# The last attention phase of a hybrid network: projections in one block, one ring of three product banks, maxima five units ahead, and full-array products without a reader

## Chip, cores and metric

One core of a Trainium2 chip. The metric is the device time of one execution in microseconds; lower is better.

## The reference

Eight layers in a row, each `x = x + layer(layernorm(x))` on x of 4 sequences, 512 tokens, 128 features: a selective scan, mixtures of experts with SwiGLU or ReLU, attentions. The change is in the seventh (phase 6), a causal attention with 16 heads of 8 features:

```python
q, k, v = x @ Wq, x @ Wk, x @ Wv          # 128 -> 16 heads x 8
scores = q @ k^T * 8 ** -0.5, later keys masked
attn = softmax(scores) @ v
out = attn @ Wo + bo
```

## The kernel before

All phases are written by hand for each engine, one program per engine, with semaphores between. Features lie on the partitions, tokens along the columns. Phase 6 (`causal_pe`, `causal_act`, `causal_pool`, `causal_dve`, `causal_sp`, L1672 to L1949) goes over 16 groups G: sequence b = G // 4 and four heads each, one head in 32 partitions. Of these 32, 24 hold q or k in three half-precision parts of 8, and one row of q carries the negative row maximum, against a one in k. A group has four units t, one for each tile of 128 keys: unit t has the scores of keys 128t to 128t+127 against the queries from 128t to 511, w = 512 - 128t columns.

The order on each engine:

- `project(i)` (L1681): the q (even i) or k (odd i) of a group, single precision, 128x128 weights times 512 columns, two instructions. ScalarE's `high(i)` (L1793, L1795) rounds it to half precision in `c_h`, VectorE's `parts(i)` (L1893) makes the three parts in `c_q` or `c_k`. Four of them stand ahead of the loop; the others are done in the loop in units 0 and 1, for the group two ahead, all through bank 7 (`MISC_BANK`).
- `maxima(G, t, j)` (L1697 on TensorE, L1880 on VectorE): the scores of query tile t against 128(t+1) keys for head j, with 32 rows, and the negative row maximum of them into `c_nm`. The 16 of the next group are spread over the units of this one. They alternate between banks 4 and 5: product n waits until maximum n - 2 is read.
- `rows(G)` (L1704) turns the 16 columns of maxima into rows once the last is there (identity as the moving side); VectorE's `add_rows` (L1888) adds them to q, giving `c_qm`. The scores of unit 0 wait for that.
- `scores(G, t, pair)` (L1717): two heads into banks 0, 1 or 2, 3; ScalarE's exponential (L1803) of both heads at once; GpSimd zeroes the later keys (L1858); `values` (L1730), single precision, four heads side by side into bank 6, two units later.
- After the fourth `values` of a group ScalarE copies the sums to `c_u` (`unnormalised`, L1810) in unit 2 of the next group, ahead of its exponentials; the `values` of unit 0 wait for that copy. SP sends `c_u` to memory (L1942) and reads it back in another layout in eight transfers (L1948, L1949). Once in four groups come the reciprocals (L1815, L1817), the product with them on GpSimd (L1848), the output projection (`project_out`, L1739) and the residual (L1905); and the value projection of the next sequence (L1686, read by L1899).

The phase starts with a layernorm (L177 to L200, L1871) and the next phase waits for the last residual.

## Time and profile before

| | us |
|---|---|
| median of 3 runs | 1824.5 (1812.26 to 1825.84) |
| profiled execution | 1820.38 |
| its span | 1818.6 |
| TensorE busy | 1337.1 (74%) |
| VectorE busy | 1054.3 (58%) |
| ScalarE busy | 884.1 (49%) |
| GpSimd busy | 887.9 (49%) |
| mean granted TensorE clock | 0.83 of 2.4 GHz |

The span is the time from the first to the last instruction of the profiled execution; busy time is the sum over an engine's own instructions. The profile puts instructions by line of the kernel. PE is TensorE and PEld its weight loads, DVE VectorE, ACT ScalarE, POOL GpSimd, SP the engine that issues transfers. "Idle" and "waits" name the engine and line that released the waiting one. The granted clock is 1.00 at 2.4 GHz and 0.50 at 1.2 GHz. Phase 6 has its projections from 1334.7 us on and its last value product at 1631.1 us.

### The profile page before, as it was taken

The numbers are of one execution on the slowest core, as the hardware profiler recorded it, in microseconds if no ns is written. First come the engines' busy times: TensorE is split into PE (matmuls) and PEld (weight loads), VectorE is DVE, ScalarE is ACT, GpSimd is POOL, SyncE is SP. The second block draws the span as 40 slices with busy tenths as digits, with TensorE's granted clock in tenths as the row PEclk, the third lists the DMA queues.
The fourth block names the chain that finished last, engine by engine and source line by source line (L and its number), as shares of the span: only waits on it lengthen the run. The fifth ranks groups of instructions, "written<-read, shape, count | busy, mean of one in ns | idle before, by whom it ended". The sixth has DMA issues, their size and how long they took to land.

```text
span 1818.6 us, 26333 instructions
## 1 busy us (share of the span) xinstructions
PE 1337.1 (74%) x8496; PEld 646.0 (36%) x8496; DVE 1054.3 (58%) x1936; ACT 884.1 (49%) x1625; POOL 887.9 (49%) x734
## 2 busy tenths in 40 slices
PE   3666552978999999999719767709878877764396
PEld 1112131873223222232308743408732122113286
DVE  5988972755766657664437654535455455535253
ACT  5766431545665656655405425408533444443283
POOL 3777834642756657667065560165611122123584
PEclk8898865988999999999859988959975567766599
DMA  9999012239998000000212210012200000110223
GB/s 259 122 155 79 0 58 59 74 98 189 86 180 3 1 1 1 1 1 1 94 57 71 60 42 0 6 57 77 85 9 17 19 25 20 27 32 19 59 79 100
DMA packets 237532, 105.63 MB, mean 58 GB/s; under 512 B 107618, under 2 KB 229090, under 8 KB 236388
## 3 DMA queue, kind: packets, MB, share of 16 engines
q1 hardware_dynamic: 227428, 83.45, 31.6%
q0 software_dynamic: 9984, 20.60, 3.4%
q8 instruction: 74, 1.21, 0.3%
q14 instruction: 46, 0.38, 0.1%
HBM read 35.79 MB, written 68.21 MB: 57 GB/s over the span
## 4 chain that ended last, share of the span: by engine, by line
PE 59%; DVE 13%; POOL 10%; issue 9%; ACT 4%; DMA 3%; SPq 1%; POOLq 0%; ACTq 0%; DVEq 0%
PE P L480 12%; PE P L1255 7%; POOL s_slots L1047 5%; PE P L1239 5%; POOL WK L365 4%; DVE WK L1880 3%; PE P L1730 3%; PE P L1681 3%; PE P L896 2%; PE P L1697 2%; PE P L1214 2%; PE P L1242 2%; PE P L917 2%; PE P L895 2%; PE P L897 2%
## 5 line engine op out<-in xcount | busy, mean ns | idle before, releaser
L1053 POOL DMA_INDIRECT s_outs<-WK x184 | 208.8, 1135 | 153.6 <-ACT WK L969 117.9
L1390 POOL TENSOR_TENSOR WK<-WK 128x1024 f32<-128x1024 f32 x96 | 234.9, 2447 | 49.5 <-ACT WK L1340 49.1
L1430 DVE TENSOR_REDUCE y<-P 128x2 f16<-128x1024 f32 x128 | 157.3, 1229 | 121.9 <-PE P L1214 121.9
L1047 POOL DMA_INDIRECT s_slots<-WK x128 | 125.5, 980 | 110.7 <-DVE WK L788 74.2
L480 PE MATMUL P<-WK,w_hl 128*128 128x256 f16 (+1 forms) x1380 | 174.3, 281 | 3.7 <-issue 1.0
L1858 POOL TENSOR_SCALAR_AFFINE_SELECT WK<-WK 128x256 f32<-128x256 f32 x128 | 51.8, 408 | 243.6 <-ACT WK L1803 241.7
L1340 ACT ACTIVATE WK<-P 128x512 f32<-128x512 f32 x256 | 138.9, 595 | 61.3 <-PE P L1242 60.8
L365 POOL TENSOR_TENSOR WK<-WK 128x512 f32<-128x512 f32 x64 | 129.8, 2030 | 52.7 <-DVE WK L407 45.0
L1803 ACT ACTIVATE WK<-P 128x1024 f32<-128x1024 f32 (+3 forms) x128 | 84.1, 706 | 134.3 <-PE P L1717 133.6
L480 PEld LDWEIGHTS P<-WK,w_hl 128*128 (+1 forms) x1380 | 133.7, 106 | 30.3 <-issue 13.1
L1880 DVE CUSTOM_DVE_ANT_0 WK<-P,WK 128x128 bf16<-128x128 f32 (+3 forms) x256 | 114.8, 488 | 50.8 <-PE P L1697 47.4
L852 PE MATMUL P<-ident_h,WK 128*128 128x128 f16 x368 | 38.1, 230 | 142.6 <-DMA WK<-s_slots 141.1
L1255 PE MATMUL P<-WK 128*64 128x512 f32 x512 | 138.1, 618 | 0.2 <-ACT WK L1340 0.2
L304 PE MATMUL P<-WK,ident_sb 128*128 128x512 f32 x128 | 81.3, 727 | 76.1 <-DVE WK L423 76.1
L1013 DVE CAST WK<-WK 128x768 f16<-128x768 f32 (+1 forms) x92 | 63.2, 687 | 124.5 <-ACT WK L958 98.0
L895 PE MATMUL P<-w_hl,WK 128*128 (+1 forms) x644 | 123.7, 221 | 9.1 <-DVE WK L1015 9.1
L934 ACT ACTIVATE WK<-P 128x512 f16<-128x512 f32 x92 | 54.6, 594 | 147.8 <-PE P L852 147.8
L896 PE MATMUL P<-w_hl,WK 128*128 (+1 forms) x644 | 124.8, 221 | 0.1
L897 PE MATMUL P<-w_hl,WK 128*128 (+1 forms) x644 | 123.3, 219 | 0.0
L1697 PE MATMUL P<-WK 32*128 32x128 f16 (+3 forms) x256 | 74.8, 391 | 50.1 <-DVE WK L1880 47.8
L969 ACT ACTIVATE WK<-P,WK 128x128 f32<-128x128 f32 x184 | 62.6, 366 | 95.4 <-PE P L897 67.7
L1424 DVE TENSOR_TENSOR WK<-WK 128x512 f16<-128x512 f32 x64 | 105.9, 1655 | 5.1 <-POOL WK L1380 5.0
(262 smaller groups left out, 2858.7 us busy)
## 6 DMA issues: line engine op xcount, KB each, us to landing
s_slots<-blank SPq DMA_DIRECT2D x4, 10270.0 KB, 74.5
WK<-s_slots SPq DMA_DIRECT2D x92, 130.0 KB
WK<-s_outs SPq DMA_DIRECT2D x32, 256.0 KB, 5.0
c_bounce<-WK SPq DMA_DIRECT2D x16, 256.0 KB, 2.0
s_outs<-WK POOLq DMA_INDIRECT x184
s_slots<-WK POOLq DMA_INDIRECT x128, 2.3
raw<-in_f_up SPq DMA_DIRECT2D x1, 2048.0 KB, 7.5
raw<-in_f_down SPq DMA_DIRECT2D x1, 2048.0 KB, 11.9
```

What stands on the lines that cost most here:

```text
L365: nc.gpsimd.tensor_tensor(m_bx[:, n % 2, :], m_u[:, n % 2, :], m_r[:, n % 4, :], ALU.mult).then_inc(m_bx_ready, 1)
L480: ins = nc.tensor.matmul(out, weights[a], moving[b], start=first and t == 0, stop=last and t == 2)
L895: nc.tensor.matmul(out, s_hh[0:m, n % 2, k, slots], w_hl[0:m, 0, w0], start=k == 0, stop=False)
L896: nc.tensor.matmul(out, s_hh[0:m, n % 2, k, slots], w_hl[0:m, 1, w0], start=False, stop=False)
L897: ins = nc.tensor.matmul(out, s_hl[0:m, n % 2, k, slots], w_hl[0:m, 0, w0], start=False, stop=sw and k == n_down - 1)
L1047: nc.gpsimd.indirect_dma_start(s_slots[q], bass.IndirectOffsetOnAxis(ap=s_pos[:, t, i:i + 1], axis=0), rows_u[:, t, i, :], None).then_inc( ...
L1053: nc.gpsimd.indirect_dma_start(s_outs, bass.IndirectOffsetOnAxis(ap=blk_u[:, slot, t, TOK_SLOT:TOK_SLOT + 1], axis=0), s_o[:, ring, t, :], ...
L1255: ins = nc.tensor.matmul(P[lo:hi, PV[g % 2], :], a_v[:, b % 2, t, v0:v0 + 64], a_pt[:, m % PBUF, o, :], start=t == 0, stop=t == T - 1)
L1340: nc.scalar.activation(a_pt[:, m % PBUF, o, :], P[:, ST[(2 * m + o) % 3], :], ACT.Exp)\
L1390: nc.gpsimd.tensor_tensor(a_sum[:, g % 2, :, :], first, a_pt[:, m % PBUF, :, :], ALU.add)\
L1430: nc.vector.tensor_reduce(out=a_nm[:, g % 2, t, 0:65:64], in_=P[:, 0:2, :], op=ALU.max, axis=AX.X, negate=True).then_inc(a_max_done, 1)
L1880: nc.vector.tensor_tensor_reduce(out=c_spare[:, n % 2, 0:w], in0=P[:, MAX_BANKS[n % 2], 0:w], in1=c_mask[:, 512 - w:512], scale=-1.0, scal ...
```

## The change

All 32 projections come ahead of the loop, two groups' worth (1024 columns) to one `project(i)`, over all eight banks in turn; `high` and `parts` take 1024 columns each, and TensorE goes on when the last `parts` is done. So q and k of all 16 groups are kept: `c_k` in `WK`, `c_q` in the weights' staging buffer `raw`, which is free by then. In the loop, maxima, rows, value projections and output projections become jobs of one numbered order that take banks 4, 5, 7 in turn; job k waits until job k - 3 is read. The maxima run five units ahead of the scores and not four (`C_AHEAD`), with the tiles of a group in the order 0, 3, 2, 1, and `rows` comes one unit after the last maximum. `values` moves from the unit's end to between its two score pairs. Ahead of every second maxima product stands a product of 128 rows, 128 columns of weights and 512 moving columns of k into the same bank, in half precision, that nobody reads. `unnormalised` is written after the exponentials of unit 1, which is the same place in ScalarE's order but for the `high` between them, now gone.

```diff
-        C_RING, C_LAG = 3, 2
-        MAX_BANKS, O_BANK, MISC_BANK = (4, 5), 6, 7
+        C_RING, C_LAG, C_AHEAD = 3, 2, 5
+        O_BANK, JOB_BANKS = 6, (4, 5, 7)
+        FIRST_UNIT, LAST_UNIT = -C_AHEAD, CU + C_LAG - 1
...
+        c_q = raw[:, 1600:5696].bitcast(F16).rearrange("p (c s) -> p c s", c=NG)
+        c_u = raw[:, 5696:6720].rearrange("p (c r i) -> p c r i", c=2, r=16)
+        c_num = raw[:, 6720:7744].rearrange("p (c s) -> p c s", c=2)
+        c_nm = raw[:, 7744:8256].bitcast(F16).rearrange("p (c t n) -> p c t n", c=2, t=T)
...
+        c_k = WK[:, 10240:14336].bitcast(F16).rearrange("p (c s) -> p c s", c=NG)
+        c_h = WK[:, 14336:15360].bitcast(F16).rearrange("p (c u s) -> p c u s", c=2, u=2)
+        c_qm = WK[:, 15360:15872].bitcast(F16).rearrange("p (c s) -> p c s", c=2)
...
+        def max_tile(m):
+            G, i = divmod(m, T)
+            return G, (0, 3, 2, 1)[i]
+        def v_unit(s):
+            b, rest = divmod(s + 10, 16)
+            return b if rest == 0 and b < NB and s > FIRST_UNIT else 0 if s == FIRST_UNIT else None
+        def out_unit(s):
+            b, rest = divmod(s - 26, 16)
+            return b if rest == 0 and 0 <= b < NB else None
+        def row_unit(s):
+            G, t = divmod(s, T)
+            return G + 1 if t == T - 1 and 0 <= G + 1 < NG else None
+        job_no, job_kind = {}, []
+        for s in range(FIRST_UNIT, LAST_UNIT + 1):
+            for kind, n in (("v", v_unit(s)), ("max", s + C_AHEAD), ("row", row_unit(s)), ("out", out_unit(s)),
+                            ("max", s + C_AHEAD)):
+                if n is not None and (kind != "max" or n < CU):
+                    job_no.setdefault((kind, n), len(job_kind))
+                    job_kind += [(kind, n)] * (2 if kind == "max" else 1)
+        job_no["out", NB - 1] = len(job_kind)
+        job_kind += [("out", NB - 1)]
+        def job_index(kind, n, j=0):
+            first = job_no[kind, n]
+            return first + j + sum(k[0] != "max" for k in job_kind[first:first + 4] if j >= 2)
...
+            def bank_of(k):
+                if k >= 3:
+                    kind, n = job_kind[k - 3]
+                    if kind == "out":
+                        pe.wait_ge(x_done, at[p] + n + 1)
+                    else:
+                        pe.wait_ge(c_job_read, sum(other[0] != "out" for other in job_kind[:k - 2]))
+                return JOB_BANKS[k % 3]
...
+                w, G0 = (cq_w, ck_w)[i % 2], 2 * (i // 2)
+                if i >= 4:
+                    pe.wait_ge(c_parts_done, i - 3)
+                for u in range(2):
+                    g = (G0 + u) % GROUPS
+                    ins = nc.tensor.matmul(P[:, 2 * (i % 4) + u, :], w[:, 128 * g:128 * g + 128], xn[:, G0 // GROUPS, :],
+                                           start=True, stop=True)
+                ins.then_inc(c_proj_ready, 1)
...
+            def maxima(m, j):
+                G, t = max_tile(m)
+                lo, w = 32 * j, 128 * (t + 1)
+                bank = bank_of(job_index("max", m, j))
+                if j % 2 == 0:
+                    nc.tensor.matmul(P[:, bank, :], c_k[:, G, 0:128], c_k[:, G, :], start=True, stop=True)
+                nc.tensor.matmul(P[:, bank, 0:w], c_q[lo:lo + 32, G, 128 * t:w], c_k[lo:lo + 32, G, 0:w],
+                                 start=True, stop=True).then_inc(c_job_ready, 1)
...
+                last = job_index("max", T * G + T - 1, 3)
+                pe.wait_ge(c_job_read, sum(other[0] != "out" for other in job_kind[:last + 1]))
...
-            for i in range(4):
+                nc.tensor.matmul(P[:, bank, :], c_wo, c_attn, start=True, stop=True).then_inc(c_job_ready, 1)
+            for i in range(NG):
                 project(i)
-            project_values(0)
-            for t in range(T):
-                for j in range(4):
-                    maxima(0, t, j)
-            pe.wait_ge(c_v_done, 1)
-            rows(0)
-            for G in range(NG):
-                b, g = G // GROUPS, G % GROUPS
-                for t in range(T):
-                    scores(G, t, 0)
-                    if G + 1 < NG:
-                        maxima(G + 1, t, 0)
-                        maxima(G + 1, t, 1)
-                    scores(G, t, 1)
-                    if G + 1 < NG:
-                        maxima(G + 1, t, 2)
-                        maxima(G + 1, t, 3)
-                    if t < 2 and G + 2 < NG:
-                        if t == 1:
-                            pe.wait_ge(c_parts_done, 2 * (G + 2) + 1)
-                        project(2 * (G + 2) + t)
-                    if t == 2 and g == 1 and b + 1 < NB:
-                        pe.wait_ge(c_parts_done, 2 * (G + 2) + 2)
-                        project_values(b + 1)
-                    if t == 2 and g == 2 and b >= 1:
-                        pe.wait_ge(c_parts_done, min(2 * (G + 2) + 2, 2 * NG))
-                        project_out(b - 1)
-                    if t == 3 and G + 1 < NG:
-                        pe.wait_ge(c_parts_done, min(2 * (G + 2) + 2, 2 * NG))
-                        if g == 1 and b + 1 < NB:
-                            pe.wait_ge(c_v_done, b + 2)
-                        if g == 2 and b >= 1:
-                            pe.wait_ge(x_done, at[p] + b)
-                        rows(G + 1)
-                    if G * T + t >= C_LAG:
-                        values(G * T + t - C_LAG)
-            for n in range(CU - C_LAG, CU):
-                values(n)
+            pe.wait_ge(c_parts_done, NG)
+            for s in range(FIRST_UNIT, LAST_UNIT + 1):
+                if 0 <= s < CU:
+                    scores(s, 0)
+                if v_unit(s) is not None:
+                    project_values(v_unit(s))
+                if s + C_AHEAD < CU:
+                    maxima(s + C_AHEAD, 0)
+                    maxima(s + C_AHEAD, 1)
+                if row_unit(s) is not None:
+                    rows(row_unit(s))
+                if out_unit(s) is not None:
+                    project_out(out_unit(s))
+                if 0 <= s - C_LAG < CU:
+                    values(s - C_LAG)
+                if 0 <= s < CU:
+                    scores(s, 1)
+                if s + C_AHEAD < CU:
+                    maxima(s + C_AHEAD, 2)
+                    maxima(s + C_AHEAD, 3)
             project_out(NB - 1)
...
-                    ins = nc.scalar.activation(c_h[:, 0, :], P[:, proj_bank(i), :], ACT.Copy)
+                    ins = nc.scalar.activation(c_h[:, 0, :, :], P[:, proj_banks(i), :], ACT.Copy)
                 else:
-                    ins = nc.scalar.activation(c_h[:, 1, :], P[:, proj_bank(i), :], ACT.Identity, bias=col("one_row"))
+                    ins = nc.scalar.activation(c_h[:, 1, :, :], P[:, proj_banks(i), :], ACT.Identity, bias=col("one_row"))
...
-            for i in range(4):
+            for i in range(NG):
                 high(i)
             for G in range(NG):
                 b, g = G // GROUPS, G % GROUPS
                 for t in range(T):
-                    if t == 2 and G >= 1:
-                        unnormalised(G - 1)
                     exponent(G, t, 0)
                     exponent(G, t, 1)
-                    if t < 2 and G + 2 < NG:
-                        high(2 * (G + 2) + t)
+                    if t == 1 and G >= 1:
+                        unnormalised(G - 1)
                     if t == 2 and g == 1 and b >= 1:
                         reciprocal(b - 1)
             unnormalised(NG - 1)
...
+                G0 = 2 * (i // 2)
+                nc.vector.scalar_tensor_tensor(out=(c_q, c_k)[i % 2][:, G0:G0 + 2, :], in0=c_h[:, i % 2, :, :],
+                                               scalar=(LOW_Q, LOW_K)[i % 2], in1=P[:, proj_banks(i), :],
                                                op0=ALU.mult, op1=ALU.add).then_inc(c_parts_done, 1)
 
             def take_values(b):
...
+            for i in range(NG):
                 parts(i)
-            take_values(0)
-            for t in range(T):
-                for j in range(4):
-                    maxima(0, t, j)
-            add_rows(0)
-            for G in range(NG):
-                b, g = G // GROUPS, G % GROUPS
-                for t in range(T):
-                    if G + 1 < NG:
-                        for j in range(4):
-                            maxima(G + 1, t, j)
-                    if t < 2 and G + 2 < NG:
-                        parts(2 * (G + 2) + t)
-                    if t == 2 and g == 1 and b + 1 < NB:
-                        take_values(b + 1)
-                    if t == 2 and g == 2 and b >= 1:
-                        residual(b - 1)
-                    if t == 3 and G + 1 < NG:
-                        add_rows(G + 1)
+            for s in range(FIRST_UNIT, LAST_UNIT + 1):
+                if v_unit(s) is not None:
+                    take_values(v_unit(s))
+                if s + C_AHEAD < CU:
+                    maxima(s + C_AHEAD, 0)
+                    maxima(s + C_AHEAD, 1)
+                if row_unit(s) is not None:
+                    add_rows(row_unit(s))
+                if out_unit(s) is not None:
+                    residual(out_unit(s))
+                if s + C_AHEAD < CU:
+                    maxima(s + C_AHEAD, 2)
+                    maxima(s + C_AHEAD, 3)
             residual(NB - 1)
```

## Rows read from the trace of the kernel before

**Rows 1.** Head of the chain of waits, 1250 to 1620 us

```profile
by line: DVE WK L1880 16.9%; PE P L1730 15.1%; PE P L1681 15.0%; PE P L1697 11.8%; PE P L480 5.0%; PE P L1717 4.7%; DVE WK L1893 3.2%; POOL s_outs L1053 3.2%; issue 2.9%; ACT WK L1795 2.8%; PE P L917 2.8%; PE P L1704 2.5%; PE P L896 2.3%; P
```

**Rows 2.** Line L1888: ns shortest/median/longest, first and last start us

```profile
L1888 DVE TENSOR_TENSOR WK<-WK,P x16: 686/689/690, 1352.1 to 1619.8; 128x512 f16<-128x512 f16 x16
```

**Rows 3.** Costliest groups, 1335 to 1640 us by shape; last line: whole execution

```profile
L1880 DVE CUSTOM_DVE_ANT_0 WK<-P,WK 128x512 bf16<-128x512 f32 x64 | 41.4, 689 | 19.4 <-PE P L1697 18.3
L1880 DVE CUSTOM_DVE_ANT_0 WK<-P,WK 128x384 bf16<-128x384 f32 x64 | 32.7, 554 | 1.6 <-PE P L1697 0.8
L1803 ACT ACTIVATE WK<-P 128x1024 f32<-128x1024 f32 x32 | 31.0, 1021 | 85.9 <-PE P L1717 85.9
...
L1880 DVE CUSTOM_DVE_ANT_0 WK<-P,WK 128x256 bf16<-128x256 f32 x64 | 24.6, 422 | 5.4 <-PE P L1697 4.0
...
L1893 DVE SCALAR_TENSOR_TENSOR WK<-WK,cols,P 128x512 f16<-128x512 f16 x32 | 23.9, 747 | 62.5 <-ACT WK L1793 36.5 <-ACT WK L1795 26.0
...
L1810 ACT ACTIVATE WK<-P 128x512 f32<-128x512 f32 x16 | 16.6, 1035 | 2.7 <-PE P L1730 2.7
...
L1880 DVE CUSTOM_DVE_ANT_0 WK<-P,WK 128x128 bf16<-128x128 f32 x64 | 16.1, 289 | 24.5 <-PE P L1697 24.3
...
L1803 ACT ACTIVATE WK<-P 128x1024 f32<-128x1024 f32 (+3 forms) x128 | 84.1, 706 | 134.3 <-PE P L1717 133.6
```

**Rows 4.** Waits by line, 1353 to 1620 us: total, times, longest

```profile
PEld P L1697 <- DVE WK L1880: 91.4, 105, 2.0
DVE WK L1880 <- PE P L1697: 47.1, 56, 1.9
```

**Rows 5.** The chain of waits in order of time: start, us, what

```profile
1532.65 2.54 DVE WK L1880 x8
1535.89 1.44 PE P L1730 x8
```

**Rows 6.** Stretches: busy time and instructions by engine, granted clock, DMA share, GB/s

```profile
1334.70:1341.00 6.30, 6.30 (x8) 2.69 (x9) 1.67 (x3) 1.88 (x3) 0.00 (x0) 0.51 0.00 0
1341.40:1348.00 6.60, 3.93 (x21) 1.71 (x19) 5.63 (x26) 0.69 (x1) 0.00 (x0) 0.97 0.00 0
1348.20:1402.40 54.20, 42.96 (x186) 11.24 (x185) 26.90 (x100) 19.08 (x28) 8.16 (x20) 0.50 0.03 8
1508.50:1515.10 6.60, 4.38 (x34) 1.20 (x34) 4.43 (x18) 4.32 (x8) 1.63 (x4) 0.98 0.11 40
1515.40:1525.40 10.00, 8.03 (x38) 1.91 (x38) 4.86 (x19) 3.02 (x4) 1.33 (x4) 0.51 0.09 15
1525.70:1535.60 9.90, 6.43 (x48) 2.57 (x48) 6.91 (x24) 5.07 (x10) 2.40 (x6) 0.99 0.12 35
```

**Rows 7.** Timeline of TensorE: start, us, instruction

```profile
1324.48 3.60 PE L177 MATMUL P<-x,center_w 128*128 128x512 f32 x8
...
1334.70 6.71 PE L1681 MATMUL P<-xn,small_w 128*128 128x512 f32 x8 [3.19 <-DVE xn L1871]
...
1513.43 1.07 PE L1730 MATMUL P<-WK 128*32 128x512 f32 x8
...
1515.66 1.22 PE L1697 MATMUL P<-WK 32*128 32x512 f16 x2 [0.79 <-DVE WK L1880]
...
1533.40 0.09 PEld L1697 LDWEIGHTS P<-WK 32*128 32x128 f16 x1 [1.13 <-DVE WK L1880]
1533.40 0.38 PE L1697 MATMUL P<-WK 32*128 32x512 f16 x1 [0.80 <-DVE WK L1880]
```

**Rows 8.** Timeline of the phase's end: ScalarE and SP

```profile
1631.16 1.03 ACT L1810 ACTIVATE WK<-P 128x512 f32<-128x512 f32 x1 [2.09 <-PE P L1730]
...
1634.91 0.33 SPq L1942 DMA_DIRECT2D c_bounce<-WK  x1
...
1641.37 0.60 SPq L1949 DMA_DIRECT2D WK<-c_bounce  x1
1643.41 0.63 ACT L1815 ACTIVATE WK<-WK 128x512 f32<-128x512 f32 x1 [11.22 <-DMA WK<-c_bounce]
```

More of the change, by code:

```diff
@@ L1622, in hybrid @@
         c_parts_done = sem("c_parts_done")
[L1623 to L1628 removed]
+        c_job_ready = sem("c_job_ready")
+        c_job_read = sem("c_job_read")
         c_st_ready = sem("c_st_ready")
@@ L1711, in scores @@
+            def scores(n, pair):
+                G, t = divmod(n, T)
+                w = S - 128 * t
+                u = 2 * n + pair
                 if t == 0 and pair == 0:
-                    pe.wait_ge(c_q_done, G + 1)
+                    row = job_index("row", G)
+                    pe.wait_ge(c_job_read, sum(other[0] != "out" for other in job_kind[:row + 1]))
                 if u >= 2:
@@ L1724, in values @@
                 if t == 0:
-                    pe.wait_ge(c_v_done, G // GROUPS + 1)
+                    v = job_index("v", G // GROUPS)
+                    pe.wait_ge(c_job_read, sum(other[0] != "out" for other in job_kind[:v + 1]))
                     if G >= 1:
@@ L1735, in project_out @@
             def project_out(b):
+                bank = bank_of(job_index("out", b))
                 pe.wait_ge(c_attn_done, b + 1)
```

90 lines of the change are left out of this document (30 added, 60 removed).

## The prediction

> **What bounds the kernel now.** I read the chain of waits for the stretch of the last attention phase first, then the steps of its loop, then the waits, then the TensorE clock by stretches. The chain says who sets the pace [rows 1]: no engine does alone. VectorE's row maxima (L1880) have 17%, the value products (L1730) 15%, the projections (L1681) 15%, the maxima products (L1697) 12%. The phase has 16 groups; the row addition that opens each one starts first at 1352.1 and last at 1619.8 us [rows 2], so a group takes (1619.8 - 1352.1) / 15 = 17.85 us. The reader should hold that against what each engine has to do in a group: VectorE's 16 maxima, two `parts` and one addition are some 9 us (16 x 0.49 + 2 x 0.75 + 0.69, less overlap) and ScalarE's eight exponentials are 84.1 / 16 = 5.3 us [rows 3]. So about half of each group is waiting. The waits say how [rows 4]: TensorE's weight loads for the next maxima product stand 91 us behind VectorE, and VectorE stands 47 us behind those products: two banks pass back and forth. And once per group everything drains: the last four maxima take 2.54 us, the rows product can start only behind them, the value product stands in TensorE's queue behind that, and only then come the next scores [rows 5]: two to three us without a maximum.
>
> The clock by stretches is the second finding [rows 6]. While TensorE ran the four first projections at 1334.7 us it had 0.51, that is 1.2 GHz; behind them it had 0.97 (2.4 GHz), through a stretch that begins with the value projection; after a stretch of maxima products alone it fell to 0.50 and stayed there for 54 us, in spite of a projection in every other unit. Later it alternates: 0.98 for 6.6 us, 0.51 for 10 us, 0.99 for 9.9 us. Each rise stands behind a projection with value products directly after it; each fall behind a stretch with maxima products of 32 rows and little else. So the clock is a term of this change, and not a fixed number.
>
> **The sum's own time.** The profiled execution took 1820.4 us with a span of 1818.6 us; the median of the runs shown is 1824.5 us, 4 us above it. I work against the profiled one.
>
> **Front: all projections first.** Removed from the loop and put ahead of it: 28 projections, each two instructions. At the low level four take 6.71 us, 1.68 each; at the high level four products of the same shape take 3.60 us including the last one's drain, 0.86 each start to start [rows 7]. I take four at the low level as now and 28 at the high level, since nothing there waits: 28 x 0.86 = 24.1 us, TensorE done at 1365.5 us instead of 1341.4. Are the other engines faster? ScalarE's copy now covers 1024 columns in about 1.02 us, as its 1024-wide exponential [rows 3]. VectorE's `parts` takes 0.75 us for 512 columns; the maxima grow by (689 - 289) / 384 = 1.04 ns per column, so 1024 take about 0.75 + 0.53 = 1.28 us [rows 3]. Both are under the 1.72 us of TensorE per pair, so they hide, but for the last pair: 1.0 + 1.3 + gaps = 2.6 us until TensorE may go on, at 1368.1. Bounds: all 28 at 1.68 us is 47 us, all at 0.86 is 24.1.
> Then the lead-in. A maximum of 512, 384, 256, 128 columns lasts 689, 554, 422, 289 ns, but the next one starts about 0.07 us before that is over: four of 512 took 2.54 us [rows 3, 5]; so 0.62, 0.48, 0.35, 0.21 us each. Five units of maxima stand ahead of the first scores: 4 x (0.21 + 0.62 + 0.48 + 0.35 + 0.21) = 7.5 us, plus value projection and its copy 1.7, plus the row step 1.2: 10.4 us, first scores at 1378.5 against 1352.9. The low clock is likely in it, as maxima are most of what TensorE does there: +0.8. **Front: +26.4 us.** I do not see it hidden by anything.
>
> **Loop: a unit at the high clock.** TensorE's order is scores 0, dead product and two maxima products, (rows), values, scores 1, dead product and two maxima products. Per tile at 2.4 GHz: scores or maxima pairs w/2.4 ns (0.21 us for 512), the value product of 512 columns 1.0 us (1.07 with its drain), of 384, 256 and 128 columns 0.76, 0.55 and 0.35 (a fixed part and its share) [rows 7]. A dead product 128x512 in half precision with all rows occurs nowhere in the trace. From below: nothing, where TensorE waits anyway. From above: as long as the slowest 512-column maxima product, 0.61 us at the low level. I take 0.21 us: such a product takes 0.61 us low and 0.38 high [rows 7], so 0.21 to 0.23 of the high one is columns and 0.17 drain, which the next product covers. There are 8 in a group: 1.7 us high, 3.4 low; as two stand in each unit where TensorE waits for VectorE, they mostly hide in the wide units and not in the narrow ones.
> With three banks TensorE may issue a maxima product while two are still to be read. I followed one group, with an exponential pair at 1.0 to 0.4 us and 0.2 to 0.3 us from a product's last column to its reader (clock times from the unit 0's first maximum):
> - unit 0 (maxima of 512, values 256): VectorE sets it, 4 x 0.62 + 0.23 = 2.7 us;
> - unit 1 (maxima 384, values 128): VectorE again, 4 x 0.48 = 1.9 us;
> - unit 2 (maxima 256, values 512): the value product waits for the copy of the previous group's sums (L1810, 1.03 us [rows 3]), which stands behind two exponentials; the second exponential of unit 1 ends at 3.85, the copy at 4.9, the values at 5.95, scores and dead product at 6.3, and the third maximum starts at 6.6, where VectorE had ended the second at 5.3: 1.4 us of maxima and 1.2 us of waiting, 2.6 us;
> - unit 3 (maxima 128, values 384): rows may start at 7.3 and end at 7.65, addition 7.85 to 8.55, values to 8.4, dead product to 8.7, third maximum from 8.95, fourth to 9.35: 2.1 us.
> That is 9.4 us. The value projection and the output product (0.9 us each, once in four groups) add 0.3; weight loads ahead of the dead products, in the two narrow units, 0.3; stretches in which the clock falls anyway, about one in six, 0.2: 10.2 us. The wait for the last maximum of the group is gone: with five units of lead it was read a unit ago. What is late next is the copy L1810.
> From below SP bounds the loop: a group's round through memory is a write, eight reads and their landing, from 1634.91 to ScalarE's start at 1643.41, 8.5 us [rows 8], and I give the next write 0.2 us more. So a group can't be under 8.7 us for long. From above: the same unit list with every TensorE time doubled is 13.0 us of work and, with the waits for ScalarE and VectorE, 14.8.
>
> **Tail.** The last group has no maxima and no dead products; it took from its addition at 1619.8 to the copy at 1631.2 us [rows 2, 8] and has the same instructions now. The end of the phase stays tied to SP: the last copy is at 1631.16, its write goes only at 1634.91 [rows 8]. I leave it as it is.
>
> **Sum.** +26.4 - 15 x (17.85 - 10.2) = +26.4 - 114.8 = -88.4 us: 1820.4 - 88.4 = **1732 us**, 4.9% less.
>
> A rule that speaks against the dead products. The rows show the load of a maxima product (32 rows) at the same start as the product itself, 1533.40 us [rows 7]. The Trainium skill, page "TensorE: Matmul & The Clock Gate", section "Part 3: Packing small matmuls — row/col tiling", says that a weight load runs beside a product in flight only when the two use different row groups; and a load of 128 columns is given as 128 / 1.2 ns. A dead product uses all rows, so by that rule each would expose some 0.1 us, 8 in a group, 0.85 us instead of my 0.3, and the sum would be an estimated 1740 us. This trace has no such mixture, so it neither agrees nor disagrees.
>
> **Rivals.**
> 1. *The dead products don't lift the clock.* For: the clock stayed at 0.50 for 54 us with a projection in every other unit [rows 6]; a dead product is over in a quarter of a projection's time (0.21 us against 0.86). Against: there are eight in a group, spread evenly, for the two projections that leave, and the group is shorter, so everything else comes denser as well. Then a group is 14.8 us: 26.4 - 15 x 3.05 = -19 us, 1801 us.
> 2. *Slower: the block of projections runs low too.* Place: the 28 projections at 1.68 us, +23 us over my front, with the loop low behind it and the lead-in 2 us longer. With 15.6 us for the group (the upper bound of the dead products in the narrow units) that is 26.4 + 25 - 15 x 2.25 = +18 us, 1838 us. It decides from a group above 14.4 us. Against: four products back to back were enough for a rise at 1341.4 [rows 6], and dense products hold 1.00 in the norm just ahead.
> 3. *Waits take over the gain.* Three engines now hand over in one order, and the ring passes all kinds of jobs: a value projection or row step that is late holds the bank of the next maxima. If each unit waits 0.45 us more than in my list, a group is 12 us: -61 us, 1759 us.
> 4. *The waits vanish.* If the copy L1810 comes in time, the group is bound by VectorE and SP, 8.9 us: -108 us, 1712 us.
>
> **Chances.** Forecast 0.60 (own range 1722 to 1745), rival 1 0.10, rival 2 0.03, rival 3 0.15, rival 4 0.12. The range reaches to rivals 3 and 4: 1712 to 1766 us. A measurement of this kernel tells about 1% from no change. Faster by over 1%: the forecast, 3, 4 and half of 1, 0.92; within 1%: the other half of 1, 0.05; slower: 0.03.
>
> **What would show it.** The additions of rows (now one per group) 10.2 us apart; first scores at 1378 us; 32 projections from 1334.7 to 1365.5; granted clock above 0.9 between 1385 and 1530; the list of waits with the value product or TensorE behind L1810, and no longer TensorE behind the last maximum at the rows product. It is wrong if the clock in the loop is 0.5 to 0.7 (rival 1), if projections take 1.7 us each after the first four (rival 2), or if SP waits for its own reads rather than for ScalarE (rival 4).

## The result, and the profile after

| | before | after |
|---|---|---|
| median | 1821.19 us (4 runs, 1812.26 to 1825.84) | 1757.88 us (4 runs, 1753.79 to 1764.47) |
| profiled execution, its span | 1820.38, 1818.6 us | 1755.85, 1754.1 us |
| mean granted TensorE clock | 0.83 | 0.864 |

The ratio is 0.967, interval 0.963 to 0.971: 3.3% less, where 4.9% was forecast. The direction is as forecast. The profiled execution is 24 us above the 1732: outside the forecast's own 1722 to 1745 us, and in the upper half of the 1712 to 1766 that reaches to its rivals 3 and 4. The difference of the two profiled spans can be laid out completely along the phase:

| part, us | before | after | difference | forecast |
|---|---|---|---|---|
| start of the projections | 1334.7 | 1336.0 | +1.3 | 0 |
| projections' start to the first row addition | 17.4 | 41.2 | +23.8 | +26.4 |
| first to last row addition, 15 groups | 267.7 | 178.0 | -89.7 | -114.8 |
| last row addition to the end | 198.8 | 198.9 | +0.1 | 0 |
| sum | 1818.6 | 1754.1 | -64.5 | -88.4 |

The start lies ahead of everything that was changed. The rest is one table with one large miss, the loop: 11.87 us a group where 10.2 was forecast. The row additions of the kernel after, which answer to [rows 2] (shortest, median, longest ns; start of the first and the last):

```profile
L1919 DVE TENSOR_TENSOR WK<-raw,P x16: 686/687/689, 1377.2 to 1555.2; 128x512 f16<-128x512 f16 x16
```

The chain of waits of the kernel after, same stretch as [rows 1]:

```profile
by line: PE P L1780 14.6%; DVE WK L1910 12.1%; PE P L1740 9.7%; PE P L1741 9.2%; PE P L1724 8.5%; PE P L480 6.1%; PE P L1766 5.6%; PE P L896 3.1%; PE P L917 2.8%; POOL s_outs L1053 2.8%; issue 2.6%; PE P L895 2.2%; PE P L1751 2.1%; PE P L89
```

What the reader is to see: the value products (L1780) now lead, the maxima on VectorE (L1910) fell from 17 to 12%, and a line that computes nothing, the dead product (L1740), has 9.7% of the path. TensorE has become the engine that sets the pace. The waits of the loop say the same, against [rows 4]: VectorE still waits for the maxima products, but TensorE's loads for the next ones stand behind VectorE for 20 us (the two rows below) and not 91.

```profile
DVE WK L1910 <- PE P L1741: 50.7, 61, 2.7
...
PEld P L1740 <- DVE raw L1910: 10.1, 39, 0.5
PEld P L1741 <- DVE raw L1910: 10.1, 35, 0.4
```

The stretches of the kernel after, as [rows 6] (window; us; busy time and count of TensorE, its weight loads, VectorE, ScalarE, GpSimd; granted clock; DMA share; GB/s). They are the block of projections, the lead-in from its second unit on with the first 22 us of the loop, a warm stretch of more than four groups, a cold one behind it, and in the last row the whole loop:

```profile
1336.00:1363.70 27.70, 27.69 (x64) 12.03 (x64) 18.56 (x15) 15.99 (x15) 0.00 (x0) 1.00 0.00 1
...
1368.90:1399.00 30.10, 29.34 (x127) 7.18 (x127) 19.67 (x83) 9.73 (x13) 4.85 (x12) 0.50 0.00 1
...
1417.00:1464.00 47.00, 44.02 (x348) 14.39 (x340) 34.67 (x144) 28.32 (x41) 15.03 (x35) 1.00 0.15 37
1467.90:1484.80 16.90, 16.75 (x86) 3.58 (x78) 7.93 (x35) 6.41 (x10) 3.67 (x9) 0.51 0.14 40
...
1377.20:1555.20 178.00, 167.28 (x1145) 50.58 (x1148) 119.90 (x498) 96.82 (x139) 52.03 (x122) 0.85 0.12 32
```

Three things stand there. All 32 projections (64 instructions in the profile) ran at 2.4 GHz. In the warm stretch TensorE is busy for 44.02 of 47.00 us, 94%: there is no room left in which dead products could hide. And the clock of the loop is 0.85, where above 0.9 had been named as the sign, with stretches at 0.5, the longest of them from the lead-in on, some 5 us behind the block of projections. Between additions the 15 groups took 11.8, 16.1, 11.7, 10.6, 10.6, 10.8, 11.5, 12.1, 14.6, 10.8, 13.1, 10.6, 11.8, 10.6 and 11.5 us. An undisturbed group at the high clock takes 10.56; the 10.8 has a value projection in it, the 11.5 an output product; the rest are those in which the clock is down for a part.

One undisturbed group, unit by unit, is what the forecast's hand list has to be held against. Timeline of TensorE, VectorE and ScalarE of the kernel after (start, us, instruction):

```profile
1429.61 0.69 DVE L1910 CUSTOM_DVE_ANT_0 WK<-P,WK 128x512 bf16<-128x512 f32 x1 [0.30 <-PE P L1741]
...
1430.08 0.39 PE L1766 MATMUL P<-WK 32*128 32x512 f16 x2
...
1430.40 0.39 PE L1740 MATMUL P<-WK 128*128 128x512 f16 x1
...
1430.72 0.39 PE L1741 MATMUL P<-WK,raw 32*128 32x512 f16 x2
...
1432.37 0.55 DVE L1910 CUSTOM_DVE_ANT_0 WK<-P,WK 128x384 bf16<-128x384 f32 x1
...
1433.61 1.04 ACT L1843 ACTIVATE raw<-P 128x512 f32<-128x512 f32 x1
...
1434.44 0.42 DVE L1910 CUSTOM_DVE_ANT_0 WK<-P,WK 128x256 bf16<-128x256 f32 x1
...
1434.75 1.07 PE L1780 MATMUL P<-WK 128*32 128x512 f32 x8 [0.36 <-DVE raw L1910]
...
1435.75 0.28 PE L1766 MATMUL P<-WK 32*128 32x256 f16 x2
...
1435.96 0.39 PE L1740 MATMUL P<-WK 128*128 128x512 f16 x1
...
1436.28 0.28 PE L1741 MATMUL P<-WK,raw 32*128 32x256 f16 x2
...
1436.60 0.42 DVE L1910 CUSTOM_DVE_ANT_0 WK<-P,WK 128x256 bf16<-128x256 f32 x1 [1.38 <-PE P L1741]
...
1437.29 0.29 DVE L1910 CUSTOM_DVE_ANT_0 WK<-P,WK 128x128 bf16<-128x128 f32 x1
...
1440.18 0.69 DVE L1910 CUSTOM_DVE_ANT_0 WK<-P,WK 128x512 bf16<-128x512 f32 x1 [0.30 <-PE P L1741]
```

Two readings. First, the units by VectorE's first maximum of each: 2.76, 2.07, 2.85 and 2.89 us, against 2.7, 1.9, 2.6 and 2.1 in the forecast. Second, the distance between starts on TensorE: from a scores pair of 512 columns to the dead product behind it 1430.40 - 1430.08 = 0.32 us, and from the dead product to the maxima pair 0.32 us again, where 512 columns alone are 512 / 2.4 = 0.21. From a scores pair of 256 (0.11 by its columns) it is 0.21 us, at 1435.75. So each change from products of 32 rows to one of all rows, and each change back, costs some 0.11 us on top. From one pair of 32-row products to the next hardly anything is lost: 0.23 us for 512 columns in e11 below, from 1445.54 to 1445.77.

### The profile page after: what moved, and what is told of

It reads as the page before. It is cut to its first block, busy times and chain, and to the rows that moved or that the text cites. A ratio compares the mean times of both kernels' runs of the same rounds, so it can differ in the third digit from the quotient of the medians.

```text
span 1754.1 us, 26513 instructions
## 1 busy us (share of the span) xinstructions
PE 1326.5 (76%) x8624; PEld 655.8 (37%) x8624; DVE 1048.1 (60%) x1920; ACT 884.9 (50%) x1609; POOL 894.6 (51%) x734
## 4 chain that ended last, share of the span: by engine, by line
PE 60%; DVE 12%; POOL 11%; issue 9%; ACT 4%; DMA 3%; SPq 1%; POOLq 0%; ACTq 0%; DVEq 0%
PE P L480 13%; PE P L1255 7%; POOL s_slots L1047 5%; PE P L1239 5%; POOL WK L365 4%; PE P L1780 3%; PE P L896 3%; PE P L1214 2%; PE P L1242 2%; DVE WK L1910 2%; PE P L917 2%; PE P L895 2%; PE P L897 2%; PE P L1740 2%; PE P L1270 2%
## 5 line engine op out<-in xcount | busy, mean ns | idle before, releaser
L1053 POOL DMA_INDIRECT s_outs<-WK x184 | 215.4, 1170 | 148.1 <-ACT WK L969 112.0
L480 PEld LDWEIGHTS P<-WK,w_hl 128*128 (+1 forms) x1380 | 133.9, 106 | 30.3 <-issue 12.1
L1910 DVE CUSTOM_DVE_ANT_0 WK<-P,WK 128x128 bf16<-128x128 f32 (+3 forms) x256 | 112.1, 488 | 52.9 <-PE P L1741 52.1
L1889 POOL TENSOR_SCALAR_AFFINE_SELECT WK<-WK 128x256 f32<-128x256 f32 x128 | 52.1, 408 | 178.0 <-ACT WK L1836 175.7
L1836 ACT ACTIVATE WK<-P 128x1024 f32<-128x1024 f32 (+3 forms) x128 | 88.9, 709 | 97.1 <-PE P L1766 96.7
L1380 POOL TENSOR_SCALAR WK<-WK 128x512 f16<-128x512 f32 x64 | 47.4, 741 | 116.4 <-ACT WK L1312 85.6
```

The lines of the kernel that those rows point to most:

```text
L480: ins = nc.tensor.matmul(out, weights[a], moving[b], start=first and t == 0, stop=last and t == 2)
L1053: nc.gpsimd.indirect_dma_start(s_outs, bass.IndirectOffsetOnAxis(ap=blk_u[:, slot, t, TOK_SLOT:TOK_SLOT + 1], axis=0), s_o[:, ring, t, :], ...
L1910: nc.vector.tensor_tensor_reduce(out=c_spare[:, k % 3, 0:w], in0=P[:, JOB_BANKS[k % 3], 0:w], in1=c_mask[:, 512 - w:512], scale=-1.0, scal ...
```

## The experiments

No kernel here alters what is computed: they leave out, add or move only products without a reader and copies. Loop times are from the profiled execution, first to last row addition. e1 to e4 ran on one chip beside one set of runs of the kernel before, so did e5 to e8, and e9 to e11, and e12 beside a set of its own; the medians of the kernel before in these four sets are 1822.41, 1820.97, 1826.25 and 1816.45 us. The projections start between 1329.3 and 1336.6 us in the profiled executions, ahead of every edit, so differences of a few us between two kernels are read from their loops and not from their totals.

### e1: the change without its dead products

```diff
-                if j % 2 == 0:
-                    nc.tensor.matmul(P[:, bank, :], c_k[:, G, 0:128], c_k[:, G, :], start=True, stop=True)
```

> The changed kernel without the products that nobody reads. Theory (they hold the clock up): granted clock of the loop 0.5 nearly throughout, a group 13 to 14 us instead of 11.9, so 1754 + 15 x 1.6 = about 1778 us (1770 to 1790). Rival (they cost TensorE as much as the clock gives back; at the high level a group holds 8 x 0.32 us of them): the clock falls just so, but a group stays at 11.5 to 12.5 us and the time at 1750 to 1762 us.

Measured: 1764.35 us (1757.38 to 1766.03), ratio 0.966 (0.957 to 0.976). That is 6.5 us above the changed kernel, and the two intervals overlap. Stretch of the whole loop of e1:

```profile
1379.00:1567.20 188.20, 156.32 (x1026) 40.37 (x1028) 118.87 (x498) 94.16 (x139) 51.35 (x122) 0.57 0.12 30
```

It fell between the two expectations, nearer to the rival. The clock does go, from 0.85 to 0.57, as the theory wants, but a group grows only from 11.87 to 12.55 us, since the loop has 119 TensorE instructions less to do at that low clock. Against its own set of runs of the kernel before it is 58 us faster: nearly the whole gain is there with no dead product.

### e2: the dead products with 32 rows

```diff
-                    nc.tensor.matmul(P[:, bank, :], c_k[:, G, 0:128], c_k[:, G, :], start=True, stop=True)
+                    nc.tensor.matmul(P[:, bank, :], c_k[lo:lo + 32, G, 0:128], c_k[lo:lo + 32, G, :], start=True, stop=True)
```

> The same number of dead products and the same 512 columns, but with 32 rows in the row group of the maxima product behind them. Theory (only the work of the whole array lifts the clock): clock as without them, near 0.5, and their own time is still paid, 8 x 0.43 us a group at the low level: slower than without them, 1780 to 1800 us. Rival (any busy time lifts it): clock above 0.85 and the time equal to the changed kernel's or a few us below, as loads of 32 rows hide better.

Measured: 1793.27 us (1789.00 to 1794.56), ratio 0.983 (0.974 to 0.992), in the range of the theory. Whole loop of e2:

```profile
1376.80:1594.50 217.70, 188.91 (x1145) 52.93 (x1147) 119.75 (x498) 96.44 (x139) 51.85 (x122) 0.52 0.10 26
```

As many instructions and columns as in the changed kernel, TensorE busy for 188.91 of 217.70 us, and the clock of the loop is 0.52 where it was 0.85. The only thing taken away is that the dead product uses all 128 rows. A dead product that doesn't lift the clock costs 14.51 - 12.55 = 2.0 us a group against e1.

### e3: the dead products in the kernel before

```diff
+                if j % 2 == 0:
+                    nc.tensor.matmul(P[:, MAX_BANKS[n % 2], :], c_k[:, g, 0:128], c_k[:, g, :], start=True, stop=True)
```

> The kernel before with the dead products alone: one ahead of every second maxima product, after the wait for its bank. Theory (lead and ring made the waits go, the clock is a second term): the clock rises to 0.9 and more in the loop, the row step at the group's end stays, a group 16 to 17 us instead of 17.85: 1800 us (1795 to 1812). Rival (the clock is the whole gain): a group near 12.5 us, 1745 us. Second rival (they only cost): 1825 to 1840 us.

Measured: 1860.03 us (1857.00 to 1861.09), ratio 1.020 (1.011 to 1.029): slower than every expectation. Whole loop of e3, the same of the kernel before, and the largest wait of VectorE in e3's loop:

```profile
1352.20:1660.20 308.00, 256.29 (x1206) 66.47 (x1210) 144.38 (x529) 114.60 (x168) 52.48 (x123) 0.65 0.07 19
```

```profile
1352.10:1619.80 267.70, 206.40 (x1086) 53.15 (x1090) 143.10 (x529) 110.71 (x168) 52.20 (x123) 0.63 0.08 21
```

```profile
DVE WK L1882 <- PE P L1699: 96.3, 109, 2.2
```

The clock hardly rose (0.63 to 0.65), and VectorE's wait for the maxima products doubled from 47.1 [rows 4] to 96.3 us. With two banks the dead product can go only when its bank is free, and so it lies on the hand-over itself: 20.54 us a group for 17.85. That the dead products don't lift the clock here stays without an explanation. In this loop they only cost; that it is the third bank which takes them off the hand-over in the changed kernel is argued and not shown, as the two kernels differ in more than that.

### e4: the copy of the sums one exponential earlier

```diff
-                    exponent(G, t, 1)
                     if t == 1 and G >= 1:
                         unnormalised(G - 1)
+                    exponent(G, t, 1)
```

> The copy of a group's sums (ScalarE) goes ahead of the second exponential of unit 1 instead of behind it. Theory (the value product of unit 2 waits for that copy): it can start up to 0.8 us earlier, a group 10.6 becomes 10.1 us, 1749 us (1745 to 1753). Rival (the copy is in time already, TensorE's own queue is what is late in unit 2): no gain, and the later exponential costs up to 0.3 us a group, 1756 to 1760 us.

Measured: 1737.05 us (1736.01 to 1739.31), ratio 0.953 (0.944 to 0.961), 21 us less than the changed kernel and 8 below the least that was expected. Whole loop and two lines of the timeline of e4:

```profile
1376.00:1541.20 165.20, 156.60 (x1145) 49.58 (x1148) 119.65 (x498) 96.47 (x139) 51.78 (x122) 0.92 0.13 34
```

```profile
1460.77 1.05 ACT L1843 ACTIVATE raw<-P 128x512 f32<-128x512 f32 x1 [0.42 <-PE P L1780]
...
1462.42 1.07 PE L1780 MATMUL P<-WK 128*32 128x512 f32 x8
```

The value product no longer starts on the heels of the copy: the copy ends 0.6 us ahead of it. Undisturbed groups go from 10.56 to 10.13 us, close to the expected amount; groups with a value projection or an output product stay at 10.8 and 11.5. Over the loop the copy by itself is thus worth about 8 x 0.43 = 3.5 us. The two profiled loops are 12.8 us apart (178.0 and 165.2), and the other 9 us are from the clock, which rose in the second group and stayed but for one lapse (0.92 for 0.85).

### e5: e4's order without the dead products

```diff
-                if j % 2 == 0:
-                    nc.tensor.matmul(P[:, bank, :], c_k[:, G, 0:128], c_k[:, G, :], start=True, stop=True)
```

> The earlier copy, and no dead products. Theory (with the copy in time TensorE is the bound of the loop, so the clock decides): clock 0.5 to 0.65, a group 12.0 to 12.8 us, 1750 to 1762 us, so that the dead products are worth 15 to 25 us here where they were worth 6 us with the late copy. Rival (8 x 0.32 us of dead time is what the loop waits for): the clock rises by itself as the group gets shorter, a group 10 us or less, 1725 to 1735 us.

Measured: 1758.61 us (1756.99 to 1759.63), ratio 0.965 (0.960 to 0.970), in the range of the theory. Whole loop of e5:

```profile
1375.80:1561.60 185.80, 157.65 (x1026) 40.34 (x1028) 118.93 (x498) 93.90 (x139) 51.43 (x122) 0.55 0.12 30
```

That is 12.39 us a group at a clock of 0.55. Against e4 that is 1.38 us a group, 20.7 us in the profiled loops, and 21.6 us in the medians (e4 ran in another set, whose kernel before was 1.4 us away). So eight dead products that are worth some 6 us in the changed kernel are worth 21.6 us once the copy is early. Their worth depends on whether the loop then keeps the clock.

### e6: e4's order with one dead product a unit

```diff
-                if j % 2 == 0:
+                if j == 0:
```

> The earlier copy, and one dead product per unit (ahead of the first maxima product) instead of two. Theory: where the clock is high a group loses 4 x 0.32 us of TensorE, 10.1 becomes 9.2 to 9.6 us; it rises later and falls more often than with two. I expect 1735 to 1748 us. Rival (TensorE's dead time dominates): 1722 to 1730 us. Second rival (the clock stays low for most of the loop): 1755 us and more.

Measured: 1731.58 us (1725.06 to 1736.37), ratio 0.951 (0.947 to 0.957), between the first two expectations. Whole loop of e6:

```profile
1372.50:1527.10 154.60, 144.46 (x1085) 43.02 (x1088) 117.74 (x498) 93.84 (x139) 51.44 (x122) 0.84 0.14 37
```

Four dead products a group hold less of the clock, 0.84 in the loop where e4 had 0.92, but an undisturbed group takes 8.8 us and not 10.1: each one that goes gives back 0.33 us.

### e7: e4's order, dead products doubled in the first eight tiles

```diff
-                    nc.tensor.matmul(P[:, bank, :], c_k[:, G, 0:128], c_k[:, G, :], start=True, stop=True)
+                    for _ in range(2 if m < 8 else 1):
+                        nc.tensor.matmul(P[:, bank, :], c_k[:, G, 0:128], c_k[:, G, :], start=True, stop=True)
```

> The earlier copy, and the dead products doubled for the maxima of the first eight units (the lead-in of five and the first three of the loop), where VectorE sets the pace. Theory (the first groups are slow because the clock falls in the lead-in, to 0.5 for some 34 us): it now stays at 1.0 from the projections on, the first two groups take 9.5 and 10.5 us instead of 11.8 and 15.1 us, lead-in 1 us shorter: 1730 us (1727 to 1733). Rival (the fall in the lead-in is from the wait for the last projections, and more dead products only add time): 1737 to 1742 us.

Measured: 1731.05 us (1730.01 to 1735.42), ratio 0.951 (0.946 to 0.957). Whole loop of e7:

```profile
1375.00:1532.70 157.70, 148.20 (x1152) 48.50 (x1154) 119.55 (x498) 96.34 (x139) 51.78 (x122) 1.00 0.14 36
```

1.00: the clock doesn't fall once in the loop, and its cold start (the second group took 15.1 us in e4 and 10.8 here) is gone. The fall behind the block of projections is not. TensorE stands idle for 2.52 us there, until the last `parts` is done; behind that idle time the clock is at 0.50 from 1364 to 1366 us, and from 1367 on it is at 1.00. So in this profile the clock comes back within some 4 us, where in the changed kernel it stayed down for 30; in e11's it doesn't fall there at all.

### e8: two banks for the jobs

```diff
-        O_BANK, JOB_BANKS = 6, (4, 5, 7)
+        O_BANK, JOB_BANKS = 6, (4, 5)
...
-                if k >= 3:
-                    kind, n = job_kind[k - 3]
+                if k >= 2:
+                    kind, n = job_kind[k - 2]
```

> The changed kernel with two banks in the ring instead of three, all else equal (late copy, dead products). Theory (the third bank is what lets VectorE read one maximum after another while TensorE does values or rows): VectorE waits in every unit, a group 13.5 us instead of 11.9, 1780 us (1770 to 1795). Rival (the lead and the order did it, a third bank adds nothing): 1754 to 1764 us.

Measured: 1831.13 us (1828.34 to 1844.94, 10 runs), ratio 1.008 (1.004 to 1.011). Whole loop of e8 and two of its waits there:

```profile
1383.30:1634.90 251.60, 212.85 (x1145) 54.37 (x1148) 124.02 (x498) 97.57 (x139) 51.89 (x122) 0.60 0.09 23
```

```profile
DVE WK L1910 <- PE P L1741: 109.7, 110, 2.6
PEld P L1740 <- DVE raw L1910: 56.2, 77, 1.3
```

The direction was expected, the size was not (1770 to 1795 us): one bank less takes back the whole gain, 73 us, and makes the kernel slightly slower than before. The ring passes from 11.87 to 16.77 us a group; the clock falls with it to 0.60, and how much of the 4.9 us is the bank by itself and how much the clock isn't separated by this run. Nor is the share of the dead products: with two banks they stand on the hand-over, as in e3, where they cost 38 us, and there is no run with two banks and none of them. e1 gives one bound: with three banks, no dead products and a clock of 0.57, still 12.55 us.

### e9, e10, e11: how many dead products, and where

All three have e4's order and e7's doubling in the first eight tiles. Behind them e9 has six dead products a group (two in the wide units, one in the narrow ones), e10 four, and e11 eight in four pairs, both ahead of the first maxima pair of the unit:

```diff
-                    for _ in range(2 if m < 8 else 1):
+                    for _ in range(2 if m < 8 else 1 if j == 0 or m % 4 in (1, 2) else 0):
...
+                    for _ in range(2 if m < 8 else 1 if j == 0 else 0):
...
+                    for _ in range(2 if m < 8 or j == 0 else 0):
```

> The earlier copy, the doubled dead products in the first eight units, and behind them six a group: one ahead of the first maxima product of every unit, a second one only in the two units with the wide maxima (512 and 384 columns), where VectorE sets the pace. Theory (the clock has to be kept, and a dead product costs 0.32 us only where TensorE is the bound): clock 1.0 throughout, a group 9.4 to 9.8 us, 1722 us (1718 to 1727). Rival (six let the clock fall somewhere): 1730 us and more.

> The same with four dead products a group behind the first eight units. Theory: 8.8 us a group where the clock is high (as the kernel with one per unit had), but one or two stretches at the low level, 1720 to 1730 us, and a wider spread than with six. Rival (the doubled lead is enough to keep it up): 1712 to 1717 us.

> As many dead products as in the kernel with the doubled lead (eight a group), but both of a unit directly one behind the other ahead of its first maxima product. Theory (a change between the whole array and row groups shows a weight load of 0.1 us, a dead product behind a dead product does not): 4 changes fewer, 0.4 to 0.8 us less a group, 1719 to 1725 us against 1731. Rival (the loads are hidden either way, only the place counts): 1728 to 1735 us.

Measured: e9 1719.58 us (1717.06 to 1726.37), ratio 0.944 (0.939 to 0.948); e10 1726.59 (1710.53 to 1734.47), 0.944 (0.939 to 0.950); e11 1718.58 (1713.62 to 1721.54), 0.943 (0.938 to 0.947). By total time the three aren't told apart; their loops differ. Undisturbed groups take 9.3, 8.8 and 9.1 us, the clock of the loop is 0.98, 0.87 and 1.00. Whole loops of e9 and of e10:

```profile
1371.40:1519.70 148.30, 138.85 (x1124) 44.14 (x1126) 119.61 (x498) 93.69 (x139) 51.43 (x122) 0.98 0.14 38
```

```profile
1377.80:1531.30 153.50, 143.56 (x1096) 42.86 (x1098) 117.65 (x498) 93.87 (x139) 51.62 (x122) 0.87 0.14 37
```

e10 swings by 24 us from run to run: its groups are the shortest, and its clock isn't held. Whole loop and a pair of e11:

```profile
1375.50:1519.30 143.80, 133.51 (x1152) 41.11 (x1154) 117.76 (x497) 93.77 (x139) 51.42 (x122) 1.00 0.15 39
```

```profile
1444.12 0.61 PE L1741 MATMUL P<-WK 128*128 128x512 f16 x2
...
1444.65 0.39 PE L1742 MATMUL P<-WK,raw 32*128 32x512 f16 x2
```

Two dead products back to back take 0.53 us to the next start, 0.21 + 0.32. e11 has the same eight as e7, in four places instead of eight, so 8 changes between 32 rows and all rows less a group (the expectation had counted 4): 8 x 0.11 = 0.9 us from the starts, 10.13 - 9.10 = 1.0 us measured. Unit by unit it fits less closely: e7's 2.76, 2.07, 2.42 and 2.89 us became 2.45, 1.95, 2.02 and 2.68. Unit 3 lost its two changes, 0.21 us; unit 2 lost 0.40, which the changes alone don't explain.

The cleanest price is e9's: behind the first eight tiles its units 2 and 3 have one dead product where e7 has two, and take 1.99 and 2.46 us. Each is 0.43 us shorter, which is 0.21 us of columns and two changes of 0.11.

### e12: the changed kernel with the doubling alone

The copy stays late, as in the change; the edit is e7's loop over the dead product.

```diff
+                    for _ in range(2 if m < 8 else 1):
```

> The changed kernel (late copy, eight dead products a group) with the dead products doubled in the first eight units, and nothing else: it shows what of the forecast's shortfall was the clock alone. Theory (the loop misses its 10.2 us a group mostly by the low stretches): clock near 1.0, groups of 10.6 us where no value projection or output product is in them, 10.9 us mean instead of 11.9, 1738 to 1744 us. Rival (with the late copy the loop is too sparse at the high level and the clock falls again further on, so the lead-in is worth only the first groups): 1746 to 1752 us.

Measured: 1743.05 us (1741.84 to 1749.80), ratio 0.959 (0.952 to 0.967). Whole loop of e12:

```profile
1377.20:1542.40 165.20, 152.81 (x1152) 48.74 (x1154) 119.54 (x498) 96.53 (x139) 51.95 (x122) 0.97 0.13 34
```

This prices most of the clock by itself: undisturbed groups stay at 10.6 us, the mean goes from 11.87 to 11.01. Three groups are still lengthened by a lapse of the clock (13.1, 11.8 and 11.8 us). Without these the 15 groups would be one of 9.8 us, the first, three of 10.8 with a value projection, three of 11.5 with an output product and eight of 10.57: 161.1 us, or 10.74 a group.

## Why the forecast was right in its direction and 24 us too low

**Front.** The structure held: ScalarE's 1024 columns took 1.02 us and VectorE's 1.28, as worked out, both hidden but for the last pair. Timeline of the kernel after, first copy, last `parts`, the value projection, the first scores:

```profile
1337.98 1.02 ACT L1826 ACTIVATE WK<-P 128x1024 f16<-128x1024 f32 x1 [2.94 <-PE P L1724]
...
1364.87 1.28 DVE L1925 SCALAR_TENSOR_TENSOR WK<-WK,cols,P 128x1024 f16<-128x1024 f16 x1 [0.52 <-ACT WK L1828]
...
1366.21 1.16 PE L1731 MATMUL P<-small_w,xn 128*128 128x128 f32 x8 [2.52 <-DVE WK L1925]
...
1377.96 0.60 PE L1766 MATMUL P<-WK 32*128 32x512 f16 x2
```

The step "four at the low level as now" missed: the block began at the high clock, 27.70 us for 30.8, -3.1. That was luck of this execution; in e7's profile the clock was 0.51 from 1334 to 1336 us, inside the block. From TensorE's end to the value projection it took 2.5 us for 2.6, and from there to the first scores 11.75 us for 11.2, at the low clock as suspected. Together -2.6 us. That is the whole difference between +23.8 and +26.4. Rival 2 (the block at the low clock) is out.

**Loop.** Its 1.7 us a group, 25.0 us in 15, come from two terms that were too small; a third was too large:

| term, us a group | forecast | measured | 15 groups | from |
|---|---|---|---|---|
| undisturbed group at the high clock | 9.4 + 0.3 | 10.56 | +12.9 | the timeline above |
| value projection and output product, first group | 0.3 | 0.18 | -1.8 | e12 without its lapses, 10.74 - 10.56 |
| stretches at the low clock | 0.2 | 1.13 | +13.9 | the rest, 11.87 - 10.74 |

*One step that failed is "weight loads ahead of the dead products, in the two narrow units, 0.3".* The loss isn't ahead of the dead product alone: it falls on each change of the rows in use, into the dead product and out of it, 0.11 us each by the starts of TensorE. Of the 16 changes that the dead products make in a group the 8 in units 2 and 3 lie open, 0.9 us, as e9 bears out; these two units took 1.04 us more than the list, and 0.3 had been allowed. In units 0 and 1, where VectorE sets most of the pace, 0.06 and 0.17 us came on top. The Trainium skill, page "TensorE: Matmul & The Clock Gate", section "Part 3: Packing small matmuls — row/col tiling", has a load hide behind a product in flight only if the two use different row groups. The trace agrees where 32-row products and products of all rows meet, with 0.32 us from start to start for 0.21 of columns. It doesn't agree within either kind. In e11 the loads of both dead products fall into the first 0.11 us of the pair (1444.11 us), the second beside a product of the same rows, and nothing is lost between the two. And e11's second scores pair and the maxima pair behind it have the same rows and start 0.23 us apart (1445.54 and 1445.77). Here the measurement decides; why only the changes cost was not settled. The prediction had set this rule beside its sum and counted it once for each dead product (0.85 us, 1740 us); the loss is there on both sides of one. It also said that the kernel before has no such mixture, but value products of all rows stand between products of 32 rows in each of its units [rows 7]. In the list's own points: the third maximum of unit 2 came 6.99 us after the first of unit 0 (1436.60 - 1429.61), forecast 6.6.

*The other is "stretches in which the clock falls anyway, about one in six, 0.2"*, less than a fifth of the real price. In the loop the clock was 0.85, with the first 20 us and more of the loop at the low level. It was at 1.00 in the block of projections, and still at 1.00 from 1366 to 1368 us, behind the 2.52 us of waiting. It went to 0.50 in the lead-in, where TensorE has almost nothing but maxima products and dead ones, while it was busy for 29.34 of 30.10 us. e12, which only doubles the dead products up to there and a little beyond, takes 0.86 of the 1.13 us away. Why a lapse comes in one group and not in another like it later in the loop was not settled.

**What is late next** was named rightly: the copy (L1810 before, L1843 now). It ends at 1434.65, and the value product of unit 2 starts at 1434.75. The profile puts that product's wait of 0.36 us down to a maximum, but it was the copy: e4 moved it, and undisturbed groups lost 0.43 us, all of it in unit 2 (2.85 to 2.42). SP, too, waits for ScalarE's copy and not for its own reads, as said. The waits of SP's queue in the kernel after:

```profile
SPq L1969 <- ACT raw L1843: 57.1, 14, 7.5
```

**Tail.** Unchanged, +0.1 us, as taken.

**The rivals.** Rival 3 (a group of 12 us, 1759 us) gave the number that came, but not by its mechanism: there is no wait of 0.45 us in each unit; units 0 and 1 are nearly on the list, and the excess is TensorE's own work in the narrow units, and the clock. Rival 1 (the dead products don't lift the clock) is out for this kernel by e2 and the 1.00 of the warm stretch; the cold start of the loop is its part that was real, and in the kernel before it holds (e3). Its group of 14.8 us is about what e2 shows (14.2 to 16.2 at the low clock). Without dead products a low-clock group is 13.0 us (e1), and the ring, the order and the block of projections alone gave 58 us of the 63. Of these, which part is the ring's, the longer lead's, the moved value product's or the block's was not taken apart. Rival 4 (VectorE and SP bound the group, 8.9 us) is where e6 and e10 arrived with 8.8, once the copy was early and half the dead products gone: not for SP's round of 8.7 us [rows 8], though. In e6's profile the chain of waits from 1488 to 1507 us, where groups take 8.81, has 45.6% for VectorE's maxima, 22.7% for the value products, 10.3% for the maxima products and 7.8% for the dead ones, and no step of SP or of a transfer.

**The best version** is e11, by its loop (143.8 us; by total time e9 is as good): 1718.58 us, some 39 us below the changed kernel's median, in another set of runs, by three edits: the copy one exponential earlier, dead products doubled for the first eight tiles, and both of a unit's side by side.

## What to carry to other kernels

A third bank in a hand-over between two engines was worth more here (73 us, with the clock's share in it, and with dead products that two banks put on the path) than all dead products (6 to 22 us): look for pairs of waits on each other before anything else. A product that only lifts the clock has to be priced like any other, at both of its edges and in the units where TensorE has no slack, and it should stand beside another of its kind; then look at where the clock falls first, here a few us behind the densest part. When one engine stops waiting, look up what the next one waits for: here it was a copy one place too late in ScalarE's queue, and moving it by one place gave 21 us, in the profiled loop 3.5 of them directly and 9 through the clock, which the denser loop kept.

## What was not expected of the hardware

- Which rows a product uses shows in the granted clock: with 32-row dead products it was 0.52 in the loop (e2), TensorE busy for 188.91 of 217.70 us; with as many of all 128 rows it was 0.85.
- It stood at 0.50 from 1368.9 to 1399.0 us with TensorE busy for 29.34 of 30.10 us, after 27.7 us of projections at 1.00, 2.5 us of waiting and a value projection.
- Changing between 32-row products and products of all rows costs 0.11 us each way at 2.4 GHz, and as much at 1.2 GHz (0.54 us from 1377.96 to 1378.50 in the lead-in, where 512 columns are 0.43). Two of all rows one behind the other cost nothing between them (0.53 us for two and one change), nor do 32-row products behind 32-row products (0.23 us for 0.21).
- The same dead products made the kernel before 2.0% slower (e3, 1.1 to 2.9%), made no difference that can be told in the changed one (e1 against it), and took 21.6 us off e4's order (e5 against e4).
